# Gate and up projection in column groups of 512, 512 and 384, with the stage order and the PSUM table written for them

### What does this kernel compute?

```python
x = u; xn = layernorm(x)
# mixer
zxbcdt = layernorm(xn, w, b) @ l2norm(in_proj_w).T * 256 ** -0.5      # 512 z, 640 xBC, 4 dt
x_, B, C = silu(conv4(xBC))                                          # causal, 4 taps
y = ssd_chunk_scan(x_, softplus(dt + dt_bias), -exp(A_log), B, C) + D * x_
g = y * silu(z); g = g * rsqrt(mean(g * g) + eps) * rms_w
mixer = g @ l2norm(out_proj_w).T
# feed-forward: blockwise FP4 quantize and dequantize (blocks of 16) ahead of every product
q = fp4(xn)
gate = q @ fp4(w_gate).T                                             # 256 -> 704
up = q @ fp4(w_up).T                                                 # 256 -> 704
ffn = fp4(silu(gate) * up) @ fp4(w_down).T                           # 704 -> 256
out = x + mixer + ffn
```

### What was edited?

The columns of the gate and up weights are laid out anew: the first 512 gate columns, the first 512 up columns, and then the last 192 gate columns with the last 192 up columns behind them, in one group of 384. A tile fills three banks with 512, 512 and 384 columns, 18 matmuls. ScalarE applies silu to 512 and to 192 columns, and VectorE multiplies 512 and 192 columns. The order of the stages of TensorE, ScalarE, GpSimd and VectorE is rewritten, and each PSUM job names its bank. The same stages run, once per block each.

The diff below is cut to its core: of the table some jobs, and the lists of TensorE, ScalarE and VectorE for one block. The removed job list, GpSimd's list, the layout of the moved weights and the stages ahead of the first block are left out.

```diff
+ff_cols = [0, 512, 1024, 2 * FF]
+F0 = ff_cols[1]
+assert ff_cols[2] == 2 * F0 and F0 == 4 * P and F0 < FF < 2 * F0
+
 jobs, ahead = [], set()
+def job(bank_, *name, of_next=False):
+    jobs.append((name, bank_))
     if of_next:
         ahead.add(name)
+job(0, "z", 3)
+job(3, "xtok", 1)
+job(7, "score", 1)
...
+job(5, "dt", of_next=True)
...
+job(7, "x", 0, of_next=True)
+job(0, "ff", 3, 0)
+job(3, "ff", 3, 1)
+job(6, "ff", 3, 2)
+job(2, "xtok", 3)
+job(4, "score", 3)
+job(7, "y", 2, 0)
+job(3, "y", 2, 1)
+job(5, "out", 1)
+job(6, "sumsq", 1)
...
+job(0, "sums", of_next=True)
+job(2, "back", of_next=True)
+job(1, "out", 2)
+job(5, "sumsq", 2)
+job(3, "ff", 0, 0, of_next=True)
+job(6, "ff", 0, 1, of_next=True)
+job(2, "ff", 0, 2, of_next=True)
+job(4, "ht", 3, 0)
+job(1, "ht", 3, 1)
+job(0, "seg", 0, of_next=True)
+job(3, "seg", 1, of_next=True)
+job(2, "cum", 0, of_next=True)
...
     def ffn_up(at, t):
         pe.wait_ge(*xqt_done.at(at))
-        for j in range(2):
-            for name, c0 in (("gate", j * FH), ("up", FF + j * FH)):
-                b = bank.of(name, t, j)
-                pe.wait_ge(*bank.emptied(at, name, t, j))
-                for n, (k, wt, x) in enumerate(thrice(wgu_hi, wgu_lo, xqt)):
-                    mm = nc.tensor.matmul(banks[b][:, 0:FH], x[:, k, t * P:(t + 1) * P],
-                                          wt[:, k, c0:c0 + FH], start=(n == 0), stop=(n == 3 * KT - 1))
-                mm.then_inc(bank.filled_sem[b], 1)
+        for j, (c0, c1) in enumerate(zip(ff_cols, ff_cols[1:])):
+            b = bank.of("ff", t, j)
+            pe.wait_ge(*bank.emptied(at, "ff", t, j))
+            for n, (k, wt, x) in enumerate(thrice(wgu_hi, wgu_lo, xqt)):
+                mm = nc.tensor.matmul(banks[b][:, 0:c1 - c0], x[:, k, t * P:(t + 1) * P],
+                                      wt[:, k, c0:c1], start=(n == 0), stop=(n == 3 * KT - 1))
+            mm.then_inc(bank.filled_sem[b], 1)
...
     def body(at, h, more):
         nxt, other = at.plus(1), (h + 1) % 2
+        in_proj(at, "z", 3, 3 * P)
+        scan_in(at, h, 1)
         ffn_up(at, 1)
-        scan_in(at, h, 1)
-        for m in range(ZT):
-            in_proj(at, "z", m, m * P)
+        in_proj(at, "z", 2, 2 * P)
+        in_proj(at, "z", 0, 0 * P)
+        in_proj(at, "z", 1, 1 * P)
+        h_turn(at, 0)
         scan_out(at, h, 0)
-        h_turn(at, 0)
-
         ffn_up(at, 2)
         scan_in(at, h, 2)
         if more:
@@ -793,29 +793,32 @@
         output(at, 0)
         if more:
             steps(nxt)
-            x_proj(nxt, 1)
+            in_proj(nxt, "x", 4, (ZT + 4) * P)
+            in_proj(nxt, "x", 1, (ZT + 1) * P)
         h_turn(at, 1)
-
+        if more:
+            in_proj(nxt, "x", 0, (ZT + 0) * P)
         ffn_up(at, 3)
         scan_in(at, h, 3)
         scan_out(at, h, 2)
         output(at, 1)
         if more:
-            x_proj(nxt, 2)
+            in_proj(nxt, "x", 2, (ZT + 2) * P)
+            in_proj(nxt, "x", 3, (ZT + 3) * P)
+            turn(nxt, "q", xn, xq_done)
+        scan_out(at, h, 3)
+        h_turn(at, 2)
+        if more:
             running_sums(nxt)
-            turn(nxt, "q", xn, xq_done)
-        h_turn(at, 2)
-
-        scan_out(at, h, 3)
         output(at, 2)
         if more:
             ffn_up(nxt, 0)
         h_turn(at, 3)
         if more:
+            log_decays(nxt, 0)
             scan_in(nxt, other, 0)
-            log_decays(nxt, 0)
             log_decays(nxt, 1)
-        output(at, TILES - 1)
+        output(at, 3)
...
     def gates(at, t):
-        for j in range(2):
-            b = bank.of("gate", t, j)
-            act.wait_ge(*bank.filled(at, "gate", t, j))
+        for j, (c0, c1) in enumerate(((0, F0), (F0, FF))):
+            b = bank.of("ff", t, 2 * j)
+            act.wait_ge(*bank.filled(at, "ff", t, 2 * j))
             act.wait_ge(*(h_done.at(at, 2 * t - 2 + j) if t else h_done.at(at.plus(-1), 2 * TILES - 2 + j)))
-            act.activation(sg[:, j * FH:(j + 1) * FH], banks[b][:, 0:FH], ACT.Silu).then_inc(sg_done.sem, 1)
+            act.activation(sg[:, c0:c1], banks[b][:, 0:c1 - c0], ACT.Silu).then_inc(sg_done.sem, 1)
...
     def body(at, h, more):
         nxt, other = at.plus(1), (h + 1) % 2
+        score_out(at, 1)
         gates(at, 1)
-        score_out(at, 1)
-        z_gates(at, range(ZT - 1))
+        z_gates(at, (0, 1, 2))
+        h_turned(at, 0)
+        z_gates(at, (3,))
         h_round(at, 1)
-        z_gates(at, (ZT - 1,))
-        h_turned(at, 0)
         if more:
             norm_again(nxt)
-
         gates(at, 2)
+        score_out(at, 2)
         square(at, 0)
-        score_out(at, 2)
-        if more:
+        if more:
+            halo(nxt, other)
             turned(nxt, "u", u2t[0], u2t_hi_done, bank.filled(at, "z", ZT - 1))
         h_round(at, 2)
         if more:
-            halo(nxt, other)
             softplus(nxt)
+            convolved(nxt, other, (0,))
             x_round(nxt)
-            convolved(nxt, other, (0,))
+        square(at, 1)
+        h_turned(at, 1)
+        if more:
+            convolved(nxt, other, (1,))
             softplus_log(nxt)
-            convolved(nxt, other, (1,))
-        h_turned(at, 1)
-
         gates(at, 3)
-        square(at, 1)
         score_out(at, 3)
         h_round(at, 3)
         if more:
-            convolved(nxt, other, (2, 3, 4))
+            convolved(nxt, other, (2,))
+            convolved(nxt, other, (3,))
+            convolved(nxt, other, (4,))
+            turned(nxt, "q", xqt[0], xqt_hi_done, bank.filled(at, "ff", TILES - 1, 2))
+            silu_x(nxt, other, (0,))
         square(at, 2)
+        h_turned(at, 2)
         if more:
             sums_high(nxt)
-            turned(nxt, "q", xqt[0], xqt_hi_done, bank.filled(at, "up", TILES - 1, 1))
-        h_turned(at, 2)
-
-        if more:
-            silu_x(nxt, other, (0, 1))
+            silu_x(nxt, other, (1,))
+            silu_x(nxt, other, (2,))
+            silu_x(nxt, other, (3,))
             gates(nxt, 0)
-            silu_x(nxt, other, (2, 3, 4))
+            silu_x(nxt, other, (4,))
+        h_turned(at, 3)
         square(at, 3)
-        h_turned(at, 3)
-        if more:
-            score_out(nxt, 0)
+        if more:
+            carries(nxt, 0)
             decays(nxt, 0)
-            carries(nxt, 0)
+            carries(nxt, 1)
             h_round(nxt, 0)
             decays(nxt, 1)
+            score_out(nxt, 0)
             decays(nxt, 2)
+            skips(nxt, other)
             decays(nxt, 3)
-            carries(nxt, 1)
-            skips(nxt, other)
...
     def h_make(at, t):
-        for j in range(2):
-            b = bank.of("up", t, j)
-            dve.wait_ge(*bank.filled(at, "up", t, j))
+        place, last = two_before(at, t)
+        dve.wait_ge(*bank.filled(place, "ht", last, 1))
+        for j, (c0, c1, from_) in enumerate(((0, F0, 0), (F0, FF, FF - F0))):
+            b = bank.of("ff", t, 1 + j)
+            dve.wait_ge(*bank.filled(at, "ff", t, 1 + j))
             dve.wait_ge(*sg_done.at(at, 2 * t + j))
-            if j == 0:
-                place, last = two_before(at, t)
-                dve.wait_ge(*bank.filled(place, "ht", last, 1))
-            dve.tensor_tensor(hv[:, t % 2, j * FH:(j + 1) * FH], sg[:, j * FH:(j + 1) * FH], banks[b][:, 0:FH],
+            dve.tensor_tensor(hv[:, t % 2, c0:c1], sg[:, c0:c1], banks[b][:, from_:from_ + c1 - c0],
                               ALU.mult).then_inc(h_done.sem, 1)
...
     def body(at, h, more):
         nxt, other = at.plus(1), (h + 1) % 2
         if more:
             norm_stats(nxt, other)
+        scan_operands(at, h, 1)
         h_make(at, 1)
         if more:
             norm_second(nxt)
-        scan_operands(at, h, 1)
-        if more:
-            dve.wait_ge(*bank.filled(at, "q", KT - 1))
-            norm_apply(nxt, other)
-        h_to_grid(at, 1)
+            norm_apply(nxt, other, bank.filled(at, "q", KT - 1))
         with_skip(at, 0)
         carry_on(at, h, 0)
         if more:
             x_peaks(nxt)
-
+        h_to_grid(at, 1)
         h_make(at, 2)
+        if more:
+            rest(nxt, "u", u2t, u2t_hi_done, u2t_done, bank.filled(at, "z", ZT - 1))
         scan_operands(at, h, 2)
+        if more:
+            x_scales(nxt)
+        carry_on(at, h, 1)
+        rms(at, 0)
+        output(at, h, 0)
         with_skip(at, 1)
-        carry_on(at, h, 1)
-        if more:
-            rest(nxt, "u", u2t, u2t_hi_done, u2t_done, bank.filled(at, "z", ZT - 1))
-        rms(at, 0)
-        if more:
-            x_scales(nxt)
+        if more:
             steps_in(nxt)
-        output(at, h, 0)
         h_to_grid(at, 2)
         if more:
             steps_out(nxt)
             x_to_grid(nxt)
+            other_taps(nxt, other, (0,), (0,))
+        h_make(at, 3)
+        if more:
             steps_end(nxt, other)
-            other_taps(nxt, other, groups[0], (0,))
-
-        h_make(at, 3)
```

(227 more changed lines are left out.)

12 lines of the change are left out of this document (2 added, 10 removed).

### Where does the old version spend its time?

The page is one execution under the profiler, slowest core; times in us unless marked ns, Lnnn a source line. Parts: engine busy times, 40 slices in busy tenths (PEclk is TensorE's granted clock), DMA queues, the critical chain, the costliest instruction groups (busy, mean ns, idle before and its releaser), DMA issues.

```text
span 2448.1 us, 45209 instructions
## 1 busy us (share of the span) xinstructions
PE 2277.8 (93%) x14146; PEld 1948.7 (80%) x14146; DVE 2051.5 (84%) x3782; ACT 1407.7 (58%) x2932; POOL 1359.2 (56%) x1285
## 2 busy tenths in 40 slices
PE   0589999999999999999999999999999999999998
PEld 0478888888888888888888888888888888888887
DVE  7788888988888888888888888898888898888884
ACT  0366565565665555665556656656556656566553
POOL 2065555665555565565565555566564666555555
PEclk9899999999999999999999999999999999999999
DMA  3001110001110010110010110010111000111000
GB/s 98 16 10 33 35 33 17 25 27 35 33 34 25 17 34 27 34 33 26 16 33 28 33 35 26 20 30 27 35 33 32 18 25 28 33 35 33 25 8 18
DMA packets 63910, 71.15 MB, mean 29 GB/s; under 512 B 4844, under 2 KB 56816, under 8 KB 63600
## 3 DMA queue, kind: packets, MB, share of 16 engines
q1 hardware_dynamic: 61560, 66.80, 9.2%
q10 hardware_dynamic: 2040, 0.54, 0.1%
HBM read 37.97 MB, written 16.78 MB: 22 GB/s over the span
## 4 chain that ended last, share of the span: by engine, by line
PE 70%; DVE 13%; ACT 6%; issue 6%; DVEq 0%; ACTq 0%
PE bank L749 15%; PE bank L626 11%; PE bank L641 10%; PE bank L758 10%; DVE xcs L1446 4%; PE bank L727 4%; PE bank L613 2%; ACT xcs L906 2%; PE bank L722 2%; PE bank L714 2%; PE bank L697 2%; PE bank L739 2%; PE bank L754 2%; DVE xv L1264 2%; PE bank L665 1%
## 5 line engine op out<-in xcount | busy, mean ns | idle before, releaser
L1446 DVE SCALAR_TENSOR_TENSOR xcs<-xraw,cw,xcs 128x512 f32<-128x512 f32 x480 | 481.7, 1051 | 4.1 <-ACT xcs L899 4.1
L749 PE MATMUL bank<-wdown_t,ht 128*128 128x256 f32 (+1 forms) x1536 | 380.7, 389 | 40.2 <-DVE hv L1458 39.4
L749 PEld LDWEIGHTS bank<-wdown_t,ht 128*128 128x128 f32 (+1 forms) x1536 | 270.9, 189 | 115.3 <-issue 43.9
L641 PE MATMUL bank<-wgu_hi,xqt_hi 128*128 128x352 f32 x1024 | 347.1, 339 | 8.2 <-ACT arena L934 4.9
L641 PE MATMUL bank<-wgu_hi,xqt_lo 128*128 128x352 f32 x1024 | 331.1, 323 | 0.0
L641 PE MATMUL bank<-wgu_lo,xqt_hi 128*128 128x352 f32 x1024 | 330.7, 323 | 0.0
L1147 POOL TENSOR_TENSOR g<-g,arena 128x512 f32<-128x512 f32 x128 | 184.4, 1441 | 181.3 <-DVE g L1503 181.3
L946 ACT ACTIVATE he<-hv 128x704 bf16<-128x704 f32 x128 | 102.0, 797 | 303.3 <-POOL hv L1131 303.3
L1131 POOL TENSOR_TENSOR hv<-hv,hrs 128x704 f32<-128x704 f32 x128 | 177.9, 1390 | 156.3 <-DVE hrs L1468 156.3
L758 PE MATMUL bank<-wout_t,g 128*128 128x256 f32 x1024 | 252.6, 389 | 0.0
L626 PE MATMUL bank<-u2t_hi,win_hi 128*128 128x512 f32 x576 | 239.0, 415 | 0.0
(11 more groups left out here) (194 smaller groups left out, 5548.0 us busy)
## 6 DMA issues: line engine op xcount, KB each, us to landing
u_norm<-in_L_attn_u SPq DMA_DIRECT2D x32, 512.0 KB, 3.5
u_in<-in_L_attn_u SPq DMA_DIRECT2D x32, 512.0 KB, 3.5
out<-u_in SPq DMA_DIRECT2D x32, 512.0 KB, 3.0
arena<-xcs SPq DMA_DIRECT2D x96, 128.0 KB, 2.4
arena<-in_L_attn_in_proj_w SPq DMA_DIRECT2D x1, 1152.0 KB
hv<-in_L_ffn_w_down SPq DMA_DIRECT2D x1, 704.0 KB
arena<-in_L_ffn_w_gate SPq DMA_DIRECT2D x1, 640.0 KB
arena<-in_L_ffn_w_up SPq DMA_DIRECT2D x1, 640.0 KB
```

Source lines behind the costliest of these rows:

```text
L641: mm = nc.tensor.matmul(banks[b][:, 0:FH], x[:, k, t * P:(t + 1) * P], wt[:, k, c0:c0 + FH], start=(n == 0), stop=(n == 3 * KT - 1))
L749: nc.tensor.matmul(banks[b][:, DIM:2 * DIM], ht[0:w, t % 2, k, :], wdown_t[0:w, k, :], start=(k == 0), stop=(k == FT - 1))
L1446: dve.scalar_tensor_tensor(out=xc[h][:, m, :], in0=xraw[:, m, j:j + BLOCK], scalar=cw[:, m, j:j + 1], in1=xc[h][:, m, :], op0=ALU.mult, op ...
```

### How long did it take before?

| | before |
|---|---|
| time, median of 3 runs | 2450.96 us (2450.39 to 2452.19) |
| time of the profiled execution | 2449.83 us |
| span of the profiled execution | 2448.1 us |
| TensorE busy (PE) | 2277.8 us, 93% of the span |
| VectorE busy (DVE) | 2051.5 us, 84% |
| ScalarE busy (ACT) | 1407.7 us, 58% |
| GpSimd busy (POOL) | 1359.2 us, 56% |
| granted TensorE clock, mean | 0.996 |
| chain that ended last | PE 70%, DVE 13%, ACT 6%, issue 6% |

### What was expected?

TensorE was taken to bound the kernel; 2451 us less 1 for the regrouping and 54 for TensorE's waits gave 2396 us, with a range of 2370 to 2448 us.

### Faster or slower?

New time over old: 0.9772, so faster.

| | before | changed |
|---|---|---|
| time, median | 2450.68 us (2449.71 to 2452.19) | 2394.89 us (2394.28 to 2395.75) |
| ratio, 95% interval | | 0.9772 (0.9755 to 0.9789) |
| time and span of the profiled execution | 2449.83, 2448.1 us | 2395.18, 2393.4 us |
| TensorE, VectorE busy | 2277.8, 2051.5 us | 2279.1, 1946.7 us |

The changed kernel is 55.8 us faster, and 2396 us was predicted. The first line of its page: TensorE is as busy as before, and VectorE is busy 105 us less with the same number of instructions.

The account below looks back on a forecast made before the run.

Parts of the forecast that it names:

- TensorE bounds the kernel: Whole kernel: TensorE is busy 93% of the span, setup included, against 84% for VectorE, so TensorE sets the time.
- The regrouping is worth about 1 us: Gate and up matmuls: a tile costs 3.81 us instead of 3.82, saving 1 us over 128 tiles; 384 columns estimated at 173.5 ns.
- The output's wait of 39.4 us goes: Tile 1's output on TensorE: given dt's bank, read long before, it no longer waits 39.4 us for VectorE's gate-up multiply.
- the transposes' wait of 19.0 us: Transposes of x on TensorE: log decays moved ahead cover about 0.6 us per wait on the last silu, 19.0 us total.
- VectorE has slack enough to follow a faster TensorE: VectorE, busy 84% of the span: it was claimed able to keep up, so about 54 us of waits would go.
- 54 of 58.4 us go: TensorE's two waits, the output's 39.4 us and the transposes' 19.0 us: about 54 of their 58.4 us would disappear.
- The way to slower: Tile 2's odd y waits for tile 3's multiply, 3.0 us a block instead of 1.24: 2490 us; slower overall, chance 0.15.

### Why the time was forecast rightly and the cause was not

The main cause: VectorE's list, taken strictly in order, had the small addition of dt ahead of two stages that were ready earlier. VectorE stood there for 63.5 us in 32 waits, and behind it lay some 37 us of its work with hardly a pause (one of 0.40 us in the stretch read). TensorE's largest wait, 39.4 us for VectorE's multiply, was where it ran into that late work: it fell to 14.1 us with nothing changed at that bank, when dt was moved, while the transposes' wait of 19.0 us stayed at 19.2. With dt alone moved behind that output and a rounding in the kernel before (and one swap on ScalarE for it), the time fell from 2450.6 to 2420.2 us, 30.4 of the 55.8 us. With dt alone put back in the changed kernel, its new lists, bank table and column groups all kept, the time rose from 2394.9 to 2437.6 us.

The second cause: VectorE's taps, the multiply-adds of the convolution, all in that late stretch, take less time. They took 1051 ns each on average before and 800 ns after, at the same shape, 116 us in 480 of them. In the old lists with dt moved, the log decays ahead of the transposes, and the output and the sum of squares of tile 1 exchanging banks, the kernel took 2418.0 us; with the taps left out for the last quarter of the columns on top, and so cut to 365.8 us in all (365.5 in the changed kernel), it took 2381.4, and a block took 70.79 us, near the changed kernel's 70.82. That is an effect of the work in the stretch, not of VectorE's total, which was 77 us above the changed kernel's (busy 2023.6 against 1946.7 us). What the taps are worth within the new lists wasn't measured.

Point by point:

- *TensorE bounds the kernel, being busy 93% against 84%.* Half right. Its own work, 70.6 us a block before and after, is what the changed kernel reaches to within 0.2 us. But most of the 2.3 us a block that it waited on top turned on VectorE: two edits of VectorE's work, dt moved and the taps shortened, took 30.4 and 36.6 us.
- *The regrouping is worth about 1 us, 384 columns take 173.5 ns.* Right in kind: the groups added to the old lists (with the two edits of the next point) gained nothing, 2444.6 against 2442.0 us, and TensorE's work in a block is the same to 0.1 us. Matmuls of 384 columns start about 178 ns apart. In the new lists the gate and up stage did get 0.3 us a block shorter, but not in the old ones (15.88 and 15.83 us), and other stages grew by as much.
- *The output's wait of 39.4 us goes because the table gives it another bank, the transposes' wait of 19.0 us because the log decays come first.* This step failed. Both waits went, but in the old kernel another bank for the output gave 2.8 us, the log decays first 0.5 us (neither can be told from nothing), and both together 7.2 us. With the other bank a wait of 23.0 us appeared at the next stage on the output's bank, and the transposes waited 32.1 us instead of 19.0; with the log decays first the output waited 46.3 us instead of 39.4.
- *VectorE has slack enough to follow a faster TensorE.* This was the wrong step beneath it. A share of 84% over the span was taken for slack everywhere; in the half of the block where TensorE waited, VectorE had next to none (one pause of 0.40 us in some 37).
- *54 of 58.4 us go.* The time fell by 55.8 us, since TensorE's waits do go almost wholly; but what took them away was another cause than the two that the sum was made of, so the near agreement of the sum is luck and no evidence for these. It was made up otherwise, too: a third wait, that of the transposes ended by VectorE's update of the state, was left out of the sum and went as well, and the first block took 5.9 us longer (75.84 against 69.94). The third wait before:

```profile
PE bank L697 <- DVE state L1514: 12.3, 14, 1.1
```

- *The way to slower, y of tile 2 waiting on the multiply of tile 3.* It didn't occur: VectorE starts that multiply at 1235.47 us in the changed kernel, and y's products with the state run from 1237.03 without a wait. The reason given, that the multiply stands further ahead in VectorE's list, holds.

The Trainium skill, "Perfetto Trace Analysis", section "Identifying the Most-Contended Engine", says that the engine with the highest occupancy should be optimized first, but that TensorE's headroom is to be judged by its arithmetic against the peak or by the busy share of its weight loads. Before, matmuls were busy 93% of the span, weight loads 80% (PEld of the page) and VectorE 84%. With the weight loads' share VectorE comes first, and the runs agree: edits on TensorE's side gave 0.3% and one on VectorE's 1.25%. The prediction went by the 93%.

Left open: which stage of the rewritten lists makes the taps shorter. That they can be longer beside GpSimd is seen in the traces, below; GpSimd's list alone wasn't tried.

### What carries over to other kernels?

A wait of the busiest engine names where it meets a late partner, not why the partner is late: follow the partner's own timeline back to its last real pause, and look what it stood for there. In an engine that works its list in order, put a stage that has to wait behind those that are ready; here one such stage, three small operations that take some 0.5 us, was worth 30 us by its move in one kernel and 43 us in the other. Before a wait is priced as a gain, ask which wait comes next on the same engine or bank, for a busy share over the span says nothing of the slack in the stretch.

### What did the runs show of the hardware?

VectorE's taps, which read two SBUF operands, run at very different speeds at one shape. In the changed kernel three of them take 2.06 us while GpSimd is idle between 1240.45 and 1246.34 us, 0.69 us each; VectorE, then GpSimd:

```profile
1242.41 2.06 DVE L1463 SCALAR_TENSOR_TENSOR xcs<-xraw,cw,xcs 128x512 f32<-128x512 f32 x3
```

```profile
1239.06 1.39 POOL L1146 TENSOR_TENSOR hv<-hv,hrs 128x704 f32<-128x704 f32 x1
1246.34 1.00 POOL L1155 TENSOR_TENSOR rg<-rq,minus_half 128x1 f32<-128x1 f32 x1 [5.90 <-DVE rq L1538]
```

Before, two of them take 3.01 us beside three GpSimd operations that follow one another closely, 1.5 us each:

```profile
1260.42 3.01 DVE L1446 SCALAR_TENSOR_TENSOR xcs<-xraw,cw,xcs 128x512 f32<-128x512 f32 x2
```

```profile
1260.34 1.41 POOL L1136 TENSOR_TENSOR hv<-hv,hs 128x704 f32<-128x704 f32 x1
1261.71 1.17 POOL L1152 TENSOR_TENSOR gsq<-gsq 128x256 f32<-128x256 f32 x1
1262.95 0.79 POOL L1154 TENSOR_TENSOR gsq<-gsq 128x128 f32<-128x128 f32 x1
```

The Trainium skill, "SBUF — State Buffer", section "Who interferes with whom", states that a VectorE instruction with two SBUF inputs contends with a GpSimd instruction that reads SBUF. These traces agree: 0.69 us apart from GpSimd, 1.5 us beside its operations of 128 to 704 columns. Not every overlap costs: beside the operation of one column at 1246.34 us above, two taps took 0.70 us each.

```profile
1246.18 1.40 DVE L1463 SCALAR_TENSOR_TENSOR xcs<-xraw,cw,xcs 128x512 f32<-128x512 f32 x2
```

Nor do fewer taps lie beside GpSimd in the changed kernel. In both, 201 of the 480 ran with no GpSimd operation beside them and took 0.74 us on average; the other 279 took 1.27 us before and 0.84 us after. What differs is which operations they meet, and how. So the order of the lists also sets how long VectorE's work takes: from 300 to 2300 us it was busy 1710.16 of 2000 us before, 62.3 us in a block of 72.87, and 1659.97 after, 58.8 us in a block of 70.82, for as many instructions.

The rewritten lists also cost something: in the first block TensorE waits 7.6 us for ScalarE's last decays, ahead of its first z projection. From the first running sums to the second the changed kernel takes 75.84 us, where the old one took 69.94.
